# Attention passes with 8 of 13 batches dense instead of 7, table buffers of 272 columns, one-hots kept in a node buffer

## The chip, the core and the metric

The kernel runs on one core of a Trainium2 chip. The core has TensorE (PE, the matrix engine), VectorE (DVE), ScalarE (ACT), GpSimd (POOL, which here issues the row gathers) and SyncE (SP, which issues plain transfers). The engines run their own instruction streams and wait for each other through semaphores. The metric is the device time of one execution in microseconds, the median of three runs; lower is better.

## The reference

Four graph layers run one after the other over one graph of 3125 nodes and 53125 edges (25000 drawn pairs in both directions and one loop per node), sorted by destination. Each layer's result is added to its input and normalised. The change touches the third layer, two graph-attention layers:

```python
def _gat_layer(x, src, dst, edge_attr, W, att_s, att_d, We, att_e, b):
    ...
    h = x @ W
    a_s = h @ att_s
    a_d = h @ att_d
    a_e = ea @ We @ att_e
    alpha = jax.nn.leaky_relu(a_s[src] + a_d[dst] + a_e, NEG_SLOPE)
    m = jax.ops.segment_max(alpha, dst, num_segments=n)
    ex = jnp.exp(alpha - m[dst])
    w = ex / jax.ops.segment_sum(ex, dst, num_segments=n)[dst]
    return jax.ops.segment_sum(w[:, None] * h[src], dst, num_segments=n) + b
```

What matters here is the last line: for each destination node, the weighted sum of the rows `h[src]` of its edges, which arrive in order of `dst`.

## The kernel before

The edges are cut into 104 batches of 512 (`BE`), four columns of 128 each. An attention layer is three phases, each ending in a barrier of all engines: `attend` (scores and weights), `attention_pass` (the weighted sum) and `settle_attention` (division, bias, activation). The function `attention_pass` runs twice, with the node rows `h` in `h_sb` (25 tiles of 128 nodes) and the sums collected in `acc`, feature by node. It handles a batch in one of two ways.

**Dense.** No row is fetched. A batch is two products, each of 256 edges. For a product, DVE makes one-hots of the source node's low part (`make_lo`, L1606, tile `plain`) and of its high part together with the place of the destination (`make_wide`, L1613 and L1614, tiles `wide_a` with 25·12 columns and `wide_b` with 25·16). ACT multiplies the low one-hot with the edge weight (`weigh_lo`, L1501, into `scratch`). PE multiplies the two (`count`, L1554 and L1555), which gives a table of 128 source-lows by 25 tiles by 20 destinations in a PSUM bank. ACT copies it into a wider table in SBUF, `counts`, at a column read from `place_a` (L1531), and DVE adds the one column that adjoining products share (`join`, L1621). When all products of a block are in the table, PE multiplies `h_sb` with it, 25 matmuls (`apply`, L1566), and DVE adds the result to `acc` (`add_dense`, L1637).

**Gathered.** POOL fetches the 512 source rows with four indirect transfers (`gather_row`, L1387) into a ring of 8 batches. DVE makes a one-hot of the destination (`make_hot`, L1600), ACT weights it (`weigh_hot`, L1508), PE does four matmuls of 64 columns (`sum_gathered`, L1577), and DVE adds the window to `acc` (`add`, L1629).

Of every 13 batches the first `AT_DENSE` = 7 are dense and the other 6 gathered. So a block is 14 products, with a table width of 232 columns; there are 8 blocks a pass, of which the last is cut into two halves of 7 products and 120 columns (`A_BLOCKS`), so the list has blocks 0 to 6 and two half blocks 7 and 8. Three tables (`TB`) of `A_COLS` = 240 columns are used in turn. In all a pass has 112 products and 48 gathered batches.

The order is written out by hand and is the same loop on PE, DVE and ACT (`block_steps`): at step n, PE counts product n, then does its share of the 25 `apply` matmuls of the block before, then a gathered batch if `G_AT` has one at n. Block 0 has no table to apply. After the last product come 7 more steps that hold the `apply` of block 8 alone. DVE and ACT work two to three products ahead (`AHEAD`). At a block's first product, DVE and ACT each read the block's places from `place_a` into registers (`loaded_starts`, L825).

POOL issues six gathered batches while `attend` still runs (`EARLY`); in the pass it is held back by the ring (`summed`) and by a pace that follows `counted`. From gathered batch `AUX_FROM` (a third of them) on, it also issues one transfer of `aux_n` for each batch (L1481), 25 in all.

The places are computed once in the prologue. A flag tells whether every product's place fits its table; if one doesn't, a slow general path runs as well (`only_when`). The buffer `cur` holds node rows between layers; during `attention_pass` nothing reads or writes it.

Of the kernel before, what the change touches and what calls it, by code (L numbers as in the profile page):

```python
# [28 lines left out]
BF16 = mybir.dt.bfloat16  # L29
# [4 lines left out]
P = 128  # L34
# [4 lines left out]
UN = 2 * LB  # L39
PAIRS = J // 2  # L40
WP, WA, WB, OFF = 20, 12, 16, 4
NSB, AT_DENSE = 8, 7
BODY = 8
TICKS = UN * PAIRS
CREDIT = 16
# [5 lines left out]
def build_program(nc, a, out):  # L51
# [9 lines left out]
    NT = -(-(N + W) // P)  # L61
# [12 lines left out]
    def sb(name, shape, dt=F32):  # L74
        return ctx.enter_context(nc.sbuf_tensor(name, shape, dt))
# [38 lines left out]
    def flat_of(t):  # L114

        return t[:, :, :].rearrange("p a b -> p (a b)")
# [19 lines left out]
    cur = sb("cur", [P, NT, P])  # L136
# [13 lines left out]
    def cut_blocks(sizes, widths, places):  # L150

        return [(sum(sizes[:k]), size, widths[k], places[k]) for k, size in enumerate(sizes)]

    SBP, ATP, LEAP, REST = PAIRS * SB_BATCHES, PAIRS * AT_DENSE, NSB - 1, 48
    M_BLOCKS = cut_blocks([SBP] * LEAP + [18, SBP - 18], [416] * LEAP + [292, 136], [0] * (LEAP + 1) + [292])
    A_BLOCKS = cut_blocks([ATP] * LEAP + [ATP // 2] * 2, [232] * LEAP + [120] * 2, [0] * (LEAP + 1) + [120])
    LAST = len(M_BLOCKS)
    M_COLS, A_COLS = [max(at + width for _, _, width, at in blocks) for blocks in (M_BLOCKS, A_BLOCKS)]
    assert max(M_COLS, A_COLS) <= 512 and LAST == len(A_BLOCKS)
    place_m, origin_m = sb("place_m", [1, NB * PAIRS], I32), sb("origin_m", [1, LAST], I32)  # L160
# [71 lines left out]
    def prologue():  # L232

        with phase("pro") as (tmp, sem):
# [29 lines left out]
            with nc.Block() as block:  # L264
# [118 lines left out]
                def _(pool):  # L383
# [17 lines left out]
                    heads = first_row.rearrange("a (s c) -> a s c", c=2 * SBP)[:, :, 0:2 * SBP:2]  # L401
                    for kind, (blocks, used, origins, places) in enumerate(((M_BLOCKS, SBP, origin_m, place_m), (A_BLOCKS, ATP, origin_a, place_a))):
                        here = slice(sum(FAR[0:kind]), sum(FAR[0:kind + 1]))
# [190 lines left out]
    def reach(engine, s, n):  # L594

        if n > 0:
            engine.wait_ge(s, n)
# [793 lines left out]
    def attention_pass(l, table, rows, rows_in):  # L1391

        with phase(f"attention{l}") as (sb, sem):
            HB, LR, WR, CR, TB = 4, 4, 3, 4, 3
# [2 lines left out]
            row_at = lo_at + LR * 2 * P  # L1397
            lo = scratch[:, lo_at:row_at].rearrange("p (r c n) -> p r c n", r=LR, c=2)
            pass_row, end_row, carry_row = [scratch[0:1, row_at + k * P:row_at + k * P + n] for k, n in enumerate((NB, NB, NB + 1))]
            plain = sb("plain", [P, LR, 2, P], BF16)  # L1400
            wide_a, wide_b = sb("wide_a", [P, WR, NT * WA]), sb("wide_b", [P, WR, NT * WB])
            counts = sb("counts", [P, TB, NT, A_COLS])
            zero = sb("zero", [P, 1])
            run = seg_max
# [26 lines left out]
            def joined_by(n):  # L1431

                return n + 1 - sum(block[0] <= n for block in A_BLOCKS)

            def adds():

                for k, w, size, n in block_steps(A_BLOCKS):
                    if k >= 2 and w == 2:
# [21 lines left out]
            with nc.Block() as block:  # L1460
# [28 lines left out]
                def _(act):  # L1489
                    def clear(k):  # L1490
                        first, _, width, at = A_BLOCKS[k]
                        reach(act, applied, min(k, NSB - 1) - TB + 1)
                        act.copy(counts[:, home(first), :, at + width - REST:at + width],
                                 zero[:, 0:1].rearrange("p (a b) -> p a b", a=1).broadcast_to([P, NT, REST])).then_inc(cleared, 1)
# [194 lines left out]
    def block_steps(blocks):  # L1689

        for k in range(LAST + 1):
            first, size = blocks[min(k, LAST - 1)][:2]
            for w in range(size):
                yield k, w, size, first + w if k < LAST else None
# [1085 lines left out]
    for l in (1, 2):  # L2780
        with nc.sbuf_tensor(f"ring{l}", [P, RING, J, P], F32) as rows:
            rows_in = [kept_sem(f"rows{l}_in{i}") for i in range(RING)]
            attend(l, x_sb if l == 1 else cur, tables[l], rows, rows_in, a_s, a_d)
            attention_pass(l, tables[l], rows, rows_in)
        if l == 2:
            counts = sb("counts", [P, 2, NT, M_COLS], BF16)
        settle_attention(l, a_s, a_d)
# [29 lines left out]
```

## Time and profile before

| what | us |
|---|---|
| three runs | 2025.25, 2032.47, 2030.72 (median 2030.72) |
| profiled execution | 2032.9 |
| its span, first to last instruction | 2031.0 |
| first attention pass in it | 1076.1 to 1346.5, 270.4 |
| second attention pass in it | 1456.1 to 1727.4, 271.3 |

The page of the profile gives each engine's busy time and share of the span, then groups of instructions by line. A query of the trace can give the same for chosen stretches: the busy time of each engine, the clock that was granted to TensorE as a share of 2.4 GHz, and the transfers. The first `add_dense` of a pass ends what belongs to block 0's table, the next ones come a block apart, so the stretches between them are the blocks of the steady part. In the timeline, instructions of one line that follow each other at once are one row with their count; the difference of two rows' starts is then what the engine spent on all of them.

### The profile page before, as it was taken

What the parts mean: (1) busy time and instruction counts of PE and PEld (TensorE: products, weight loads), DVE (VectorE), ACT (ScalarE), POOL (GpSimd) and SP (SyncE); (2) the same over time, 40 slices, a digit from 0 to 9 for tenths busy, and PEclk for the clock granted to TensorE, in tenths of its full rate; (3) what the DMA queues carried; (4) which work ended last, traced back from release to release, by engine and by line L of the source; (5) the groups of instructions that cost most, each with busy time, mean ns of one, the idle gap of its engine ahead of it and who ended that gap; (6) DMA issues with size and microseconds to landing.
All of it is one profiled execution on the core that took longest, in us unless ns stands there. A gap on an engine that the chain in (4) does not pass through costs nothing. (4 is left out here: it accounts for less than half of the span.)

```text
span 2031.0 us, 43212 instructions
## 1 busy us (share of the span) xinstructions
PE 1712.9 (84%) x13175; PEld 1369.5 (67%) x13175; DVE 1442.9 (71%) x4926; ACT 993.0 (49%) x2598; POOL 982.1 (48%) x998
## 2 busy tenths in 40 slices
PE   6699988888894799999567999967589999299996
PEld 5588877777773666677554878856468888166664
DVE  5788888888885899896666666555766664744656
ACT  2466655555554566564305777631277775411100
POOL 3777777777773000000366777735577775300000
PEclk9899999999996699999668999977699999699998
DMA  6877776677760345454352111107221111344442
GB/s 189 236 211 230 204 224 206 200 224 212 206 194 15 98 160 202 168 200 152 111 144 62 45 42 43 47 14 203 67 66 43 42 42 37 123 163 183 197 163 87
DMA packets 145072, 276.88 MB, mean 136 GB/s; under 512 B 28295, under 2 KB 88333, under 8 KB 141556
## 3 DMA queue, kind: packets, MB, share of 16 engines
q1 hardware_dynamic: 105102, 191.71, 29.2%
q0 software_dynamic: 35456, 79.88, 14.0%
q10 hardware_dynamic: 4278, 2.42, 0.5%
q8 instruction: 114, 1.87, 0.4%
q14 instruction: 122, 1.00, 0.2%
HBM read 228.82 MB, written 45.08 MB: 135 GB/s over the span
## 5 line engine op out<-in xcount | busy, mean ns | idle before, releaser
L1023 POOL DMA_INDIRECT gated_rows<-p_tab,src_idx x416 | 433.9, 1043 | 141.8 <-issue 131.1
L1387 POOL DMA_INDIRECT ring<-table,src_idx x384 | 380.3, 990 | 150.4 <-issue 93.1
L2230 PE MATMUL bank<-counts,mean_xs 128*128 128x416 bf16 (+2 forms) x1350 | 219.5, 321 | 31.7 <-DVE mean_xs L1718 31.7
L1121 ACT ACTIVATE gated_sig<-gated_pre 128x512 f32<-128x512 f32 x208 | 131.2, 631 | 211.3 <-DVE gated_pre L1193 211.3
L1052 PE MATMUL bank<-gated_wide_q,gated_comb 128*128 128x256 f32 x832 | 220.3, 388 | 2.4 <-DMA gated_wide_q<-q_tab 2.4
L2230 PEld LDWEIGHTS bank<-counts,mean_xs 128*128 128x128 bf16 x1350 | 126.2, 98 | 115.9 <-issue 34.0
L1566 PEld LDWEIGHTS bank<-attention_counts,h_sb 128*128 128x128 f32 x900 | 157.5, 190 | 63.6 <-ACT attention_counts L1531 5.1
L1193 DVE TENSOR_TENSOR gated_pre<-bank,gated_rows 128x512 f32<-128x512 f32 x208 | 142.7, 686 | 75.1 <-PE bank L1052 43.1
L1566 PE MATMUL bank<-attention_counts,h_sb 128*128 128x232 f32 (+1 forms) x900 | 191.9, 341 | 3.5 <-DVE attention_counts L1621 3.0
L1555 PE MATMUL bank<-attention_wide_b,scratch 128*128 128x400 f32 x448 | 189.1, 504 | 0.0
L1501 ACT ACTIVATE scratch<-attention_plain,w_c 128x128 f32<-128x128 bf16 x448 | 153.5, 391 | 32.9 <-issue 22.7
L1554 PE MATMUL bank<-attention_wide_a,scratch 128*128 128x300 f32 x448 | 158.5, 436 | 13.1 <-ACT scratch L1501 7.3
L2419 POOL IOTA attend_spare_at<- 128x25 f32 x1 | 0.2, 163 | 337.8 <-POOLq L687 337.8
L1862 ACT CAST mean_counts<-bank 128x500 f32 x208 | 124.9, 601 | 75.9 <-PE bank L1914 66.2
L1052 PEld LDWEIGHTS bank<-gated_wide_q,gated_comb 128*128 128x128 f32 x832 | 151.8, 203 | 14.5 <-issue 2.8
L1531 ACT COPY attention_counts<-bank 128x475 f32 (+1 forms) x224 | 125.9, 562 | 47.6 <-PE bank L1555 43.7
L1508 ACT ACTIVATE scratch<-scratch,w_tab 128x64 f32<-128x64 f32 x384 | 102.2, 336 | 82.9 <-DVE scratch L1600 82.9
L1930 PE MATMUL bank<-mean_counts,mean_xs 128*128 128x416 bf16 (+2 forms) x675 | 136.8, 321 | 0.0
L1621 DVE TENSOR_TENSOR attention_counts<-attention_counts,bank 128x25 f32 x206 | 40.4, 196 | 135.2 <-ACT attention_counts L1531 134.3
L1060 PE MATMUL bank<-ident,gated_silu 128*128 128x128 f32 x416 | 82.8, 281 | 56.3 <-ACT gated_siluT L1126 54.8
L1069 PE MATMUL bank<-gated_w,gated_siluT 128*128 128x128 f32 x832 | 128.0, 277 | 0.0
L1060 PEld LDWEIGHTS bank<-ident,gated_silu 128*128 128x128 f32 x416 | 51.6, 143 | 97.9 <-DVE gated_silu L1199 70.2
(417 smaller groups left out, 4022.3 us busy)
## 6 DMA issues: line engine op xcount, KB each, us to landing
counts<-count_tabs SPq DMA_DIRECT2D x16, 2675.0 KB, 9.6
scratch<-in_edge_attr_dram SPq DMA_DIRECT2D x51, 512.0 KB, 4.0
count_tabs<-mean_counts SPq DMA_DIRECT2D x8, 2675.0 KB, 11.0
gated_relr<-rel_rows SPq DMA_DIRECT2D x104, 128.0 KB
gated_ids<-id_rows SPq DMA_DIRECT2D x26, 512.0 KB
gated_wide_q<-q_tab SPq DMA_DIRECT2D x208, 64.0 KB
attend_hot_lo<-low_hots SPq DMA_DIRECT2D x52, 256.0 KB, 3.9
gated_ea<-in_edge_attr_dram SPq DMA_DIRECT2D x51, 256.0 KB
```

The source lines that it names most:

```text
L1023: pool.indirect_dma_start(out=rows[:, q % TICKS, c, :], out_offset=None, in_=p_tab, in_offset=bass.IndirectOffsetOnAxis(ap=src_idx[:, b, j ...
L1052: mm = pe.matmul(PRE[q % 2][:, c * 2 * P:(c + 1) * 2 * P], comb[:, u, k, c, :], wide_q[:, u, c, :], start=True, stop=True)
L1060: mm = pe.transpose(ST[:, c * P:(c + 1) * P], silu[:, q % 2, c, :], ident[:, :])
L1121: act.activation(flat(sig[:, q % 4, :, :]), flat(pre[:, q % 2, :, :]), ACT.Sigmoid).then_inc(sig_ready, 1)
L1193: dve.tensor_tensor(flat(pre[:, q % 2, :, :]), PRE[q % 2][:, :], flat(rows[:, q % TICKS, :, :]), ALU.add).then_inc(pre_ready, 1)
L1387: pool.indirect_dma_start(out=rows[:, n % RING, j, :], out_offset=None, in_=table, in_offset=bass.IndirectOffsetOnAxis(ap=src_idx[:, gathe ...
L1501: ins = act.activation(lo[:, n % LR, c, :], plain[:, n % LR, c, :], ACT.Copy, scale=w_c[:, b, 2 * k + c:2 * k + c + 1])
L1554: pe.matmul(to[:, :, 0:WA], lo[:, n % LR, 0, :], wide_a[:, n % WR, :], start=True, stop=False, skip_group_check=True)
L1555: pe.matmul(to[:, :, OFF:WP], lo[:, n % LR, 1, :], wide_b[:, n % WR, :], start=False, stop=True, skip_group_check=True).then_inc(counted, 1)
L1566: mm = pe.matmul(BANKS_D[k % 2][:, 0:width], h_sb[:, m, :], counts[:, home(first), m, at:at + width], start=(m == 0), stop=(m == NT - 1), ...
L1930: mm = pe.matmul(BANKS_D[k % 2][:, 0:width], xs[:, m // 3, m % 3, :], counts[:, home(first) % TABS, m // 3, at:at + width], start=(m == 0) ...
L2230: mm = pe.matmul(BANKS_D[q % ND][:, 0:width], xs[l][:, m // 3, m % 3, :], counts[:, s % 2, m // 3, at:at + width], start=(m == 0), stop=(m ...
```

## The change

`AT_DENSE` goes from 7 to 8. So of every 13 batches 8 are dense and 5 gathered: 16 products a block, 128 a pass, and 40 gathered batches a pass in place of 48. The table's width goes from 232 to 264 columns (136 in place of 120 in the half blocks), and its buffer, still three of them, from 240 to 272 columns. The one-hots `plain`, `wide_a` and `wide_b` lose their own buffers and become views of `cur`, with the same shapes and types.

```diff
-NSB, AT_DENSE = 8, 7
+NSB, AT_DENSE = 8, 8
...
-    A_BLOCKS = cut_blocks([ATP] * LEAP + [ATP // 2] * 2, [232] * LEAP + [120] * 2, [0] * (LEAP + 1) + [120])
+    A_BLOCKS = cut_blocks([ATP] * LEAP + [ATP // 2] * 2, [264] * LEAP + [136] * 2, [0] * (LEAP + 1) + [136])
...
-            plain = sb("plain", [P, LR, 2, P], BF16)
-            wide_a, wide_b = sb("wide_a", [P, WR, NT * WA]), sb("wide_b", [P, WR, NT * WB])
+            plain_at = WR * NT * (WA + WB)
+            plain = flat_of(cur)[:, plain_at:plain_at + LR * P].bitcast(BF16).rearrange("p (r c n) -> p r c n", r=LR, c=2)
+            wide_a = flat_of(cur)[:, 0:WR * NT * WA].rearrange("p (r n) -> p r n", r=WR)
+            wide_b = flat_of(cur)[:, WR * NT * WA:WR * NT * (WA + WB)].rearrange("p (r n) -> p r n", r=WR)
```

The order on PE at the start of block 1, before. A product is the rows of `attention_wide_a` and `attention_wide_b`, an `apply` matmul is the row of `attention_counts`, and a gathered batch is the row of `ring`:

```order
L1554 MATMUL bank<-attention_wide_a,scratch 128x25x12
L1555 MATMUL bank<-attention_wide_b,scratch 128x25x16
L1566 MATMUL bank<-attention_counts,h_sb 128x232
L1554 MATMUL bank<-attention_wide_a,scratch 128x25x12
L1555 MATMUL bank<-attention_wide_b,scratch 128x25x16
L1566 MATMUL bank<-attention_counts,h_sb 128x232 x2
L1577 MATMUL bank<-scratch,ring 128x64 x4
```

The same place after the change, where the lines have moved by two and the one-hots are called `cur`:

```order
L1556 MATMUL bank<-cur,scratch 128x25x12
L1557 MATMUL bank<-cur,scratch 128x25x16
L1568 MATMUL bank<-attention_counts,h_sb 128x264
L1556 MATMUL bank<-cur,scratch 128x25x12
L1557 MATMUL bank<-cur,scratch 128x25x16
L1568 MATMUL bank<-attention_counts,h_sb 128x264 x2
L1579 MATMUL bank<-scratch,ring 128x64 x4
```

The two pieces are alike step by step; each `apply` matmul is 32 columns wider, and further on a gathered batch stands after every three or four products where it stood after every two or three.

On POOL, the first gathers of the pass and the first `aux_n` transfers, before:

```order
L1387 DMA ring<-table,src_idx 128x128 x44
L1481 DMA aux_n<-aux_rows,seg_last 128x4
L1387 DMA ring<-table,src_idx 128x128 x4
L1481 DMA aux_n<-aux_rows,seg_last 128x4
L1387 DMA ring<-table,src_idx 128x128 x4
```

After:

```order
L1387 DMA ring<-table,src_idx 128x128 x32
L1483 DMA aux_n<-aux_rows,seg_last 128x4
L1387 DMA ring<-table,src_idx 128x128 x4
L1483 DMA aux_n<-aux_rows,seg_last 128x4
L1387 DMA ring<-table,src_idx 128x128 x4
```

The `aux_n` transfers begin three gathered batches earlier, and behind the last of them 8 gathers are left in place of 28.

## Rows read from the trace of the kernel before

**Rows 1.** The page: the span, then busy time of each engine, share, instructions.

```profile
span 2031.0 us, 43212 instructions
PE 1712.9 (84%) x13175; PEld 1369.5 (67%) x13175; DVE 1442.9 (71%) x4926; ACT 993.0 (49%) x2598; POOL 982.1 (48%) x998
```

**Rows 2.** Stretches of the first pass: start:end, length, busy time and instructions per engine.

```profile
core 0: us, PE busy (x) PEld busy (x) DVE busy (x) ACT busy (x) POOL busy (x), PEclk, DMA share, GB/s
1076.07:1111.70 35.63, 28.69 (x111) 17.64 (x111) 25.12 (x82) 25.56 (x76) 26.21 (x26) 0.91 0.25 71
...
1150.49:1183.70 33.21, 33.13 (x164) 26.73 (x163) 19.95 (x69) 23.38 (x68) 25.29 (x27) 1.00 0.16 44
1183.70:1214.00 30.30, 30.30 (x148) 24.34 (x148) 19.56 (x69) 22.50 (x67) 23.29 (x24) 1.00 0.16 43
```

**Rows 3.** POOL by line, 1150.49 to 1311.56: count, busy, mean ns, idle before.

```profile
L1387 POOL DMA_INDIRECT ring<-table,src_idx x103 | 101.2, 982 | 31.4 <-issue 27.1 <-PE bank L1555 4.0 <-PE bank L1577 0.3
...
L1481 POOL DMA_INDIRECT aux_n<-aux_rows,seg_last x23 | 22.6, 982 | 7.0 <-issue 7.0
```

**Rows 4.** Waits of PE for a gathered row: first pass from block 1, second pass.

```profile
PE bank L1577 <- DMA ring<-table,src_idx: 0.4, 1, 0.4
...
PE bank L1577 <- DMA ring<-table,src_idx: 1.1, 1, 1.1
```

**Rows 5.** Timeline of PE and ACT in block 6: start, length, engine, line, count.

```profile
1684.66 1.34 PE L1566 MATMUL bank<-attention_counts,h_sb 128*128 128x232 f32 x6
...
1685.83 0.67 PE L1554 MATMUL bank<-attention_wide_a,scratch 128*128 128x300 f32 x2
...
1686.34 0.83 PE L1555 MATMUL bank<-attention_wide_b,scratch 128*128 128x400 f32 x2
...
1687.01 1.73 PE L1566 MATMUL bank<-attention_counts,h_sb 128*128 128x232 f32 x8
...
1687.39 0.69 ACT L1501 ACTIVATE scratch<-attention_plain,w_c 128x128 f32<-128x128 bf16 x2
...
1688.58 1.00 PE L1577 MATMUL bank<-scratch,ring 128*128 128x64 f32 x8
...
1689.41 0.72 PE L1554 MATMUL bank<-attention_wide_a,scratch 128*128 128x300 f32 x2
...
1690.64 1.34 PE L1566 MATMUL bank<-attention_counts,h_sb 128*128 128x232 f32 x6
```

**Rows 6.** Timeline of PE, the end of the first pass (half blocks).

```profile
1340.19 5.81 PE L1566 MATMUL bank<-attention_counts,h_sb 128*128 128x120 f32 x50 [0.26 <-issue]
```

**Rows 7.** Timeline of PE in block 0: the starts of six products.

```profile
1097.88 0.72 PE L1554 MATMUL bank<-attention_wide_a,scratch 128*128 128x300 f32 x2
...
1099.74 0.74 PE L1554 MATMUL bank<-attention_wide_a,scratch 128*128 128x300 f32 x2 [0.47 <-issue]
...
1102.19 0.72 PE L1554 MATMUL bank<-attention_wide_a,scratch 128*128 128x300 f32 x2
...
1104.95 0.74 PE L1554 MATMUL bank<-attention_wide_a,scratch 128*128 128x300 f32 x2 [1.37 <-issue]
...
1107.39 0.72 PE L1554 MATMUL bank<-attention_wide_a,scratch 128*128 128x300 f32 x2
...
1108.81 0.74 PE L1554 MATMUL bank<-attention_wide_a,scratch 128*128 128x300 f32 x2
```

**Rows 8.** The reading of places by line: ns min/median/max, first and last start.

```profile
L825 DVEq TENSOR_LOAD <-place_a x16: 1322/2252/3182, 1076.3 to 1683.7; - x16
L825 ACTq TENSOR_LOAD <-place_a x16: 1211/2207/3067, 1078.5 to 1683.0; - x16
```

**Rows 9.** Timeline of PE in block 1 of each pass.

```profile
1115.80 0.74 PE L1554 MATMUL bank<-attention_wide_a,scratch 128*128 128x300 f32 x2 [0.64 <-ACT scratch L1501]
...
1496.24 0.74 PE L1554 MATMUL bank<-attention_wide_a,scratch 128*128 128x300 f32 x2 [0.63 <-ACT scratch L1501]
```

## The prediction

> **What bounds the kernel now.** I read the page first: PE is busy for 1712.9 us of a span of 2031.0, more than any other engine [rows 1]. That is an average over many stages, so the stage that is changed has to be looked at by itself. The two attention passes take 270.4 and 271.3 us. In the steady blocks, between one `add_dense` and the next, PE is busy 33.13 us of 33.21 and 30.30 of 30.30, at a granted clock of 1.00, which is 2.4 GHz; DVE has 20 us of work there and ACT 23 [rows 2]. So nothing that DVE or ACT does is late. POOL is nearer than its busy time shows: from 1150.49 to 1311.56 it issued 103 gathers and 23 `aux_n` transfers, 123.8 us busy, and sat 34.1 us in the pauses of about 0.3 us behind each issue [rows 3]. Together that is 157.9 of 161.1 us, or 1.25 us for each transfer. POOL is about 2% short of being the bound itself, and it did hold PE up, once in each pass, for 0.4 and 1.1 us [rows 4]. So the stage has two nearly full engines, PE with no idle time and POOL with a little, and the change moves work from the second to the first.
>
> Is a busy PE a full PE? The starts say so. Six `apply` matmul instructions take from 1684.66 to 1685.83, 0.195 us each; eight take from 1687.01 to 1688.58, 0.196 each; the next two, of 300 columns, 0.51 us, 0.255 each; two of 400 columns 0.67, 0.335 each [rows 5]. The spacing grows by 0.00083 to 0.00087 us for each column, while the eight instructions of a gathered batch, with 64 columns, start about 0.11 us apart (1.00 us for eight) [rows 5]. So what is below 0.11 us is hidden behind the weight loads, and what is above is columns. From this come the prices, counted from start to start: a product is 0.51 + 0.67 = 1.18 us, an `apply` instruction 0.196 (two instructions make one f32 matmul), a gathered batch 0.83 us (1688.58 to 1689.41) and 0.05 more that the product behind it takes (1689.41 to 1690.64 is 1.23), so 0.88. A check on two neighbouring blocks: 28 x 1.18 + 100 x 0.196 + 12 x 0.88 = 63.2 us, against 33.21 + 30.30 = 63.5 measured [rows 2].
>
> **The change part by part.** First PE in a steady block. It gets two products more (+2.36), one gathered batch less (-0.88), and 50 `apply` instructions of 264 columns in place of 232: 32 x 0.00084 x 50 = +1.34 (1.32 to 1.39 by the two slopes). That is +2.82 us a block, all of it on the path, since PE never waits there. Blocks 1 to 6 make 6 x 2.82 = +16.9 us.
>
> Half blocks 7 and 8 together have two products more (+2.36), one gathered batch less (-0.88) and the wider `apply` of block 6 (+1.34). Their own two `apply` runs go from 120 to 136 columns: now 50 take 5.81 us [rows 6], about 0.113 each, at the floor that the weight loads set; 136 columns at 0.00084 are 0.114, so +0.1 for each run. Together +3.0.
>
> Block 0 is not bound by PE (28.69 busy of 35.63 [rows 2]); a product goes there through DVE, ACT and PE and waits in between. A product without a gathered batch took 1.86 and 1.42 us to the next, one with it 2.45 and 2.44 [rows 7]. Two more products and a gathered batch less: 2 x 1.64 - 0.81 = +2.5, between 1.8 and 3.1 by the single intervals.
>
> The reading of the places changes in kind. It holds DVE for 1.32 to 3.18 us, the median in the middle of the two, so half of the reads are short and half long [rows 8]. A block has 14 numbers, 56 bytes, so every second block starts at an odd multiple of 8 bytes; with 16 numbers, 64 bytes, all blocks start as block 0 does. I take it that all will then be like the short half. The long read at the start of block 1 is the only one that PE sees, since there is no work in reserve behind block 0: 0.64 and 0.63 us [rows 9]. I count -1.3 for both passes. If a read goes by the count of numbers instead, the long one becomes 3.18 x 16/14 = 3.6 us and it is +0.9 for both passes. In the later blocks a longer read would be covered: the weighted one-hot that PE takes at 1689.41 was ready at 1688.08, behind a long read, 1.3 us early [rows 5].
>
> POOL issues 32 gathers less a pass, 40 us by the price above. It is worth only what PE waits for gathers now, 0.4 and 1.1 us: -1.5 for both passes, and nothing at the least. POOL's queue has the `aux_n` transfers in it too, and with them a gathered batch costs it 5 x 1.25 = 6.3 us; PE will ask for one every (31.75 + 2.82) / 5 = 6.9 us, where it now asks every 63.5 / 12 = 5.3 and POOL falls behind. So no wait takes the place of the one that goes.
>
> The one-hots in `cur` I cost at nothing: the same instructions with the same shapes and types, in a buffer that nothing else touches between the barriers of the phase. DVE's and ACT's extra work for two products is hidden behind PE, with 10 us free on each in a block; if that cover went, a product costs ACT about 1.3 us and DVE 1.3. The wider tables cost the copies nothing, since ACT still copies 475 columns and clears 48 per tile. In the prologue the places of 128 products are computed instead of 112, in instructions on one partition; I take nothing.
>
> **The sum.** Two passes: 2 x (2.5 + 16.9 + 3.0) = 44.8, less 1.3, less 1.5: +42.0 us. Against the profiled execution (2031.0 of span, 2032.9 in all) that is 2074.9. The median of the runs is 2.2 lower, so the forecast for the median is 2030.7 + 42 = **2073 us**.
>
> Here a page speaks against this sum. The Trainium skill, "Trainium Kernel Development and Optimization", Performance Expectations, says that the matmuls' busy time is a bad metric, because they are pipelined, and to go by utilisation and the weight loads' share of the time. That share is 24.34 of 30.30 us, 80% [rows 2], and by that rule a fifth of PE would be free. Here the starts, which pipelining does not blur, disagree.
>
> The same skill, "TensorE: Matmul & The Clock Gate", Back-to-back issue gap, gives for a stream of loads and matmuls 81 ns at 128 columns and 131 ns at 512, far less for each column than the rows here. By those figures 32 columns would cost about 4 ns an instruction, by an estimate from that page, and the sum would be about 16 us smaller. The measured 0.196, 0.255 and 0.335 us for 232, 300 and 400 columns decide against it.
>
> **The rivals.** (1) *Columns are free*: the wider `apply` keeps its 0.196 us, because something other than columns sets its spacing. Against it is the slope above; for it, only that a weight load is shown as busy for nearly as long as an `apply` instruction's spacing (24.34 of 30.30 us is 80% for all of them). It takes 14 x 1.34 = 18.8 us away: 2054. (2) *POOL is the bound*, and PE only looks full. Then the 32 transfers that go, 40 us a pass, are the gain, and the time is 2030.7 - 80 = 1951, or something between that and no change. For it: POOL's 98% in the middle of the pass. Against: PE's 63.5 us are its own prices to 0.5%, and PE waited 1.5 us for rows in both passes. It decides from the point at which PE's starts stand further apart than its columns need, which no row shows. (3) *DVE and ACT become late*: a block start with the longer reads eats the 1.3 us in reserve and stalls PE by 1 us or more at seven block starts of each pass. That is 14 to 20 us more, 2087 to 2093. (4) *It does more than it says*: a place doesn't fit the table and the general path runs. On the average of 53125 / 3125 = 17 edges a node, the last of 16 products begins 15 x 256 / 17 = 226 columns in, and 264 - 20 = 244 are allowed. The general path gathers all 104 batches, 416 transfers at 1.25 us, 520 us in each of the two passes and more behind them: over 3000.
>
> **How the numbers follow.** The forecast has 0.87, rival 1 has 0.04, rival 2 has 0.04 (three quarters of it a gain, the rest no difference), rival 3 has 0.04, rival 4 has 0.01. The forecast's own bounds: block 0 is 1.3 us less or more for both passes, the reads and the gather waits may give nothing, or a loss of 0.9 (+3.7 at most), the columns' slope moves it by 0.7, and the runs of before spread from 5.5 below their median to 1.8 above. That is 2065 to 2080, and with a part of rival 3 the range is **2063 to 2083**. A measurement of this kernel can tell about 0.5%, some 10 us, from no change; the forecast is 42 us away. So faster 0.03, within 0.5% 0.02, slower 0.95.
>
> **What would show it.** In the profile after: the stretches between `add_dense` some 34.5 us long on average with PE busy throughout; `apply` instructions 0.22 us apart; POOL with waits for `counted` of several us a block in place of its pauses alone; no wait of PE for a gathered row; reads of places near 1.3 us, all alike. The passes would be about 291 us long. It is wrong if the blocks are shorter than 33 us (columns or products cheaper than their starts say), if PE has idle time at the block starts (rival 3), or if time moves outside the two passes, where nothing of this sum lies.

## The result and the profile after

The changed kernel takes 2067.5 us, the median of eight runs from 2061.3 to 2072.1. Eight runs of the kernel before have a median of 2030.6. The ratio is 1.018, with a 95% interval from 1.0163 to 1.0197: slower by 37 us, where 42 were forecast.

The profiled execution took 2074.0 us, its span 2072.1. Its page, the span and the engines' busy time, to be set beside [rows 1]:

```profile
span 2072.1 us, 43388 instructions
...
PE 1757.8 (85%) x13175; PEld 1383.4 (67%) x13175; DVE 1473.5 (71%) x5022; ACT 1018.5 (49%) x2630; POOL 915.6 (44%) x934
```

PE is 45 us busier and POOL 67 us less. PE's first product and the last run of `apply` matmuls of the first pass, in the timeline (start, length, line, count):

```profile
1080.85 1.37 PE L1556 MATMUL bank<-cur,scratch 128*128 128x300 f32 x2 [2.19 <-ACT scratch L1503]
...
1362.32 6.03 PE L1568 MATMUL bank<-attention_counts,h_sb 128*128 128x136 f32 x50 [0.20 <-issue]
```

From the one to the end of the other are 287.5 us. The same two marks before are 1077.28 and 1346.00 (the end of [rows 6]), 268.7 us. The second pass went from 268.5 to 287.7. So the two passes together took 38.0 us longer, and that is the whole difference of the medians, within 1 us. (The table ahead of the prediction begins the second pass of before 1 us too early: it lasts 270.2 us, like the first.) The profiled execution shows 3 us more outside the passes. They lie in the mean layer's build, an earlier stage that the change doesn't touch: from its first product to its last `apply` it took 301.2 us here and 298.1 in the profile of before. The two versions below that also have 8 dense batches took 294.8 and 298.2 there, so this is spread between executions.

Two steady blocks, from the first `apply` matmul of a block to that of the next (each mark here and below is about 0.1 us ahead of it), first after, then two of before (length, then busy time of each engine, granted clock, transfers):

```profile
core 0: us, PE busy (x) PEld busy (x) DVE busy (x) ACT busy (x) POOL busy (x), PEclk, DMA share, GB/s
...
1150.72:1185.14 34.42, 34.42 (x155) 26.13 (x154) 22.04 (x74) 24.67 (x70) 24.44 (x25) 1.00 0.15 40
1185.14:1219.56 34.42, 34.42 (x155) 26.13 (x154) 22.11 (x74) 24.72 (x70) 24.38 (x25) 1.00 0.14 39
```

```profile
1144.13:1175.76 31.63, 31.63 (x155) 25.50 (x154) 20.16 (x68) 23.02 (x67) 24.12 (x25) 1.00 0.16 43
1175.76:1207.64 31.88, 31.80 (x155) 25.58 (x154) 19.58 (x68) 22.89 (x68) 24.46 (x25) 1.00 0.16 43
```

PE has no pause of more than 0.1 us in them, at a granted clock of 1.00. The blocks cut at `add_dense` in [rows 2] alternated between 30.3 and 33.2 us because that mark is DVE's, and DVE was late in every second block; cut at PE's own first `apply`, they are 31.6 to 31.9. All twelve blocks 1 to 6 of the two passes, in us:

| | block 1 | 2 | 3 | 4 | 5 | 6 |
|---|---|---|---|---|---|---|
| before, first pass | 32.52 | 31.63 | 31.88 | 31.63 | 32.10 | 32.25 |
| before, second pass | 32.52 | 31.62 | 31.87 | 31.62 | 31.88 | 32.96 |
| after, first pass | 34.50 | 34.42 | 34.42 | 34.41 | 34.42 | 34.42 |
| after, second pass | 34.49 | 34.42 | 34.42 | 34.42 | 34.42 | 34.41 |

Within a block, the timeline of PE after, which answers to [rows 5]:

```profile
1186.88 1.05 PE L1568 MATMUL bank<-attention_counts,h_sb 128*128 128x264 f32 x4
1187.77 1.00 PE L1579 MATMUL bank<-scratch,ring 128*128 128x64 f32 x8
1188.61 0.72 PE L1556 MATMUL bank<-cur,scratch 128*128 128x300 f32 x2
1189.17 0.83 PE L1557 MATMUL bank<-cur,scratch 128*128 128x400 f32 x2
1189.84 0.61 PE L1568 MATMUL bank<-attention_counts,h_sb 128*128 128x264 f32 x2
1190.28 0.67 PE L1556 MATMUL bank<-cur,scratch 128*128 128x300 f32 x2
1190.79 0.83 PE L1557 MATMUL bank<-cur,scratch 128*128 128x400 f32 x2
1191.46 1.05 PE L1568 MATMUL bank<-attention_counts,h_sb 128*128 128x264 f32 x4
```

Four `apply` instructions take 0.89 us, 0.2225 each; a product 1.18 (1190.28 to 1191.46); a gathered batch 0.84 and 0.05 that the product behind it takes.

POOL by line from 1157.11 to 1330.54, to be set beside [rows 3], and the reading of places, beside [rows 8]:

```profile
L1387 POOL DMA_INDIRECT ring<-table,src_idx x92 | 90.2, 980 | 40.7 <-PE bank L1557 20.7 <-issue 18.7 <-PE bank L1579 1.2
...
L1483 POOL DMA_INDIRECT aux_n<-aux_rows,seg_last x21 | 20.1, 957 | 6.4 <-issue 6.4
```

```profile
L825 DVEq TENSOR_LOAD <-place_a x16: 1106/1112/1115, 1079.9 to 1720.8; - x16
L825 ACTq TENSOR_LOAD <-place_a x16: 1011/1020/1210, 1082.0 to 1720.1; - x16
```

POOL now waits for PE's count of products, 20.7 us of 173 where it had 4.0 of 161. The reads are all short. And from block 1 to the end of the first pass, these are all the waits of PE that the view lists (releaser, us in total, times, longest):

```profile
PE bank L1568 <- DVE attention_counts L1623: 0.7, 1, 0.7
PE bank L1568 <- issue: 0.2, 1, 0.2
```

No row of `ring` is among them any more, and none in the second pass.

### The profile page after: what moved, and what is told of

Its sections match the earlier page's. It is cut to its first block and busy times, and to the rows that moved or that the text cites. A ratio compares the mean times of both kernels' runs of the same rounds, so it can differ in the third digit from the quotient of the medians.

```text
span 2072.1 us, 43388 instructions
## 1 busy us (share of the span) xinstructions
PE 1757.8 (85%) x13175; PEld 1383.4 (67%) x13175; DVE 1473.5 (71%) x5022; ACT 1018.5 (49%) x2630; POOL 915.6 (44%) x934
## 5 line engine op out<-in xcount | busy, mean ns | idle before, releaser
L1387 POOL DMA_INDIRECT ring<-table,src_idx x320 | 317.0, 991 | 176.5 <-PE bank L1557 78.5
L1568 PE MATMUL bank<-attention_counts,h_sb 128*128 128x264 f32 (+1 forms) x900 | 216.2, 363 | 1.8 <-DVE attention_counts L1623 1.4
L1557 PE MATMUL bank<-cur,scratch 128*128 128x400 f32 x512 | 216.5, 505 | 0.0
L1556 PE MATMUL bank<-cur,scratch 128*128 128x300 f32 x512 | 179.0, 432 | 15.8 <-ACT scratch L1503 15.1
L1533 ACT COPY attention_counts<-bank 128x475 f32 (+1 forms) x256 | 144.2, 563 | 95.1 <-PE bank L1557 86.6
L1503 ACT ACTIVATE scratch<-cur,w_c 128x128 f32<-128x128 bf16 x512 | 175.8, 392 | 19.7 <-DVE cur L1608 12.7
L1623 DVE TENSOR_TENSOR attention_counts<-attention_counts,bank 128x25 f32 x238 | 46.6, 196 | 155.1 <-ACT attention_counts L1533 154.8
L1557 PEld LDWEIGHTS bank<-cur,scratch 128*128 128x128 f32 x512 | 98.4, 192 | 32.8 <-issue 1.3
L1608 DVE TENSOR_TENSOR cur<-lo_iota,src_lo 128x256 bf16<-128x256 bf16 x256 | 107.3, 420 | 13.8 <-ACT scratch L1503 13.8
```

Of the source, the lines that this page charges most:

```text
L1387: pool.indirect_dma_start(out=rows[:, n % RING, j, :], out_offset=None, in_=table, in_offset=bass.IndirectOffsetOnAxis(ap=src_idx[:, gathe ...
L1503: ins = act.activation(lo[:, n % LR, c, :], plain[:, n % LR, c, :], ACT.Copy, scale=w_c[:, b, 2 * k + c:2 * k + c + 1])
L1533: act.copy(counts[:, home(n), :, skip:A_COLS][:, :, bass.ds(values[n % ATP], WP - skip)], frm[:, :, skip:WP]).then_inc(copied, 1)
L1556: pe.matmul(to[:, :, 0:WA], lo[:, n % LR, 0, :], wide_a[:, n % WR, :], start=True, stop=False, skip_group_check=True)
L1557: pe.matmul(to[:, :, OFF:WP], lo[:, n % LR, 1, :], wide_b[:, n % WR, :], start=False, stop=True, skip_group_check=True).then_inc(counted, 1)
L1568: mm = pe.matmul(BANKS_D[k % 2][:, 0:width], h_sb[:, m, :], counts[:, home(first), m, at:at + width], start=(m == 0), stop=(m == NT - 1), ...
```

## The experiments

The theory on trial: in the passes PE is the bound with work that its starts price exactly; POOL is the next bound, close behind; the views of `cur` are free. The rivals are those of the prediction.

**The one-hots alone.**

```diff
-NSB, AT_DENSE = 8, 8
+NSB, AT_DENSE = 8, 7
-    A_BLOCKS = cut_blocks(..., [264] * LEAP + [136] * 2, ... + [136])
+    A_BLOCKS = cut_blocks(..., [232] * LEAP + [120] * 2, ... + [120])
```

(against the changed kernel)

> 7 dense batches and 232 columns as before, but the one-hots as views of cur. My theory: they cost nothing, so no difference from before (within 5 us), and blocks 1 to 6 start 31.6 to 31.9 us apart on PE as before. Rival: the place of the one-hots changes how fast DVE, ACT or PE go over them, which would show as another duration of the lines that make the one-hots (0.42, 0.37, 0.42 us) or of the products' 0.252 and 0.336 us from start to start.

2034.3 us against 2032.3 in the same runs, ratio 1.001 (0.9997 to 1.0023). The one-hots by line on DVE, in four blocks:

```profile
L1616 DVE TENSOR_SCALAR cur<-code_iota,code 128x400 f32<-128x400 f16 x56 | 24.0, 428 | 0.0
L1608 DVE TENSOR_TENSOR cur<-lo_iota,src_lo 128x256 bf16<-128x256 bf16 x56 | 23.6, 421 | 8.7 <-ACT scratch L1503 8.5 <-issue 0.2
L1615 DVE TENSOR_SCALAR cur<-code_iota,code 128x300 f32<-128x300 f16 x56 | 21.5, 384 | 0.0
```

421, 384 and 428 ns are what they took in their own buffers (420, 387 and 426 ns in the same four blocks of before), and the blocks are 31.62 and 31.89 us long. The place of the one-hots costs nothing.

**The columns alone.** Seven dense batches with wider tables. The last 64 columns are cleared in place of 48, so that what the narrower windows leave is empty.

```diff
-NSB, AT_DENSE = 8, 8
+NSB, AT_DENSE = 8, 7
+    REST_A = 64
-                        act.copy(counts[:, home(first), :, at + width - REST:at + width],
+                        act.copy(counts[:, home(first), :, at + width - REST_A:at + width],
```

> 7 dense batches, but tables of 264 columns (136 in the half blocks), of which the last 64 are cleared instead of 48; one-hots in cur. It isolates the columns. My theory: each apply instruction goes from 0.196 to 0.2225 us from start to start, +1.34 us for each of seven whole blocks and 0.2 for the halves, +9.6 us a pass; PE then asks for gathered rows more slowly, so the 2 us a pass that PE waits now shrink: +15 to +19 us in all, about 2047. Rival (columns are free because PE has room): no difference from before.

2046.4 us, ratio 1.0073 (1.0051 to 1.0096), +14 us, a little under the 15 to 19 expected; in the profiled execution the two passes took 17 us longer than in that of before. The two blocks that answer to those above:

```profile
1143.00:1175.95 32.95, 32.95 (x155) 25.50 (x154) 20.18 (x68) 23.53 (x67) 25.09 (x26) 1.00 0.16 41
1175.95:1208.94 32.99, 32.99 (x155) 25.53 (x154) 19.63 (x68) 23.51 (x69) 25.30 (x26) 1.00 0.16 41
```

31.63 becomes 32.95: +1.32 us for 50 instructions with 32 more columns, against 1.34 forecast. It also shows that the quarter of a microsecond by which every second block was longer (31.88) nearly goes once PE has more to do. Rival 1, columns for nothing, falls.

**Eight columns less.**

```diff
-    A_BLOCKS = cut_blocks(..., [264] * LEAP + ...
+    A_BLOCKS = cut_blocks(..., [256] * LEAP + ...
```

> The changed kernel with tables of 256 columns in place of 264 (the half blocks stay at 136). My theory: apply instructions start 0.2155 us apart in place of 0.2225, 350 of them a pass, so 2.4 us a pass less than the changed kernel: 4.8 us less, +32 us against before. Rival (the columns' price comes in steps or not at all): the same as the changed kernel, +37 us.

2065.8 us, ratio 1.016 (1.014 to 1.0181). Beside the changed kernel's 1.018 the intervals overlap, so the times don't decide; the trace does:

```profile
1145.48:1179.57 34.09, 34.09 (x155) 26.17 (x154) 22.16 (x74) 24.58 (x70) 24.40 (x25) 1.00 0.16 40
```

34.42 becomes 34.09 us, -0.33 for 8 x 50 columns, as 8 x 0.00084 x 50 = 0.34 has it. Eight columns are priced like 32; smaller steps weren't tried.

**The other way: six dense batches.**

```diff
-NSB, AT_DENSE = 8, 8
+NSB, AT_DENSE = 8, 6
-    A_BLOCKS = cut_blocks(..., [264] * LEAP + [136] * 2, ... + [136])
+    A_BLOCKS = cut_blocks(..., [200] * LEAP + [104] * 2, ... + [104])
```

> The other way: 6 dense batches of 13, 56 gathered ones a pass, tables of 200 columns. If PE alone sets the pace, as the price list has it, each block loses about 2.8 us and the time falls by some 38 us, to 1993. My theory has POOL as the next bound, 2% away: it now has 200 gathers and 25 other transfers in the pass at 1.26 us, 283 us, and about 16 us of PE behind the last, so a pass takes about 300 us in place of 270: +50 to +60 us, about 2085, with PE waiting for gathered rows for over 30 us a pass.

2089.8 us, ratio 1.0295 (1.0269 to 1.032), +58 us. PE's waits in the first pass from block 1 on, and a stretch as long as one block:

```profile
PE bank L1579 <- DMA ring<-table,src_idx: 31.5, 17, 3.9
```

```profile
1206.10:1250.40 44.30, 34.92 (x158) 26.99 (x157) 18.09 (x62) 21.80 (x65) 33.63 (x36) 0.89 0.18 43
```

The blocks begin at 30.0 and 28.8 us, as PE's prices say (31.63 - 2.8), and grow to 44 once POOL has used up its lead. POOL is busy for 33.6 us of these 44.3, and 36 pauses of about 0.3 us behind its issues are nearly all of the rest. PE now waits for gathered rows, up to 3.9 us at a time, and the granted clock sinks to 0.89 on average of this stretch, from the upper level of 2.4 GHz to the lower of 1.2 and back, so that PE's own work gets longer too. Seven dense batches stand between two bounds: at six POOL is the bound, at eight PE is.

**Half of the gathers, same work on PE.**

```diff
-                        for j in range(J):
+                        for j in range(2):
                             reach(pool, counted, (J * (n - RING + 2) + j) * NDW // (J * NGB))
                             gather_row(pool, table, rows, rows_in, n, j)
...
-                        pe.wait_ge(rows_in[n % RING], 64 * (n // RING + 1))
+                        pe.wait_ge(rows_in[n % RING], 32 * (n // RING + 1))
-                            mm = pe.matmul(BANKS_G[n % 2][:, 0:W], rows[:, n % RING, j, :], hot[:, n % HB, j, :],
+                            mm = pe.matmul(BANKS_G[n % 2][:, 0:W], rows[:, n % RING, j % 2, :], hot[:, n % HB, j, :],
```

(against the kernel before, and `EARLY`'s loop in the same way)

> The kernel before with two row transfers for a gathered batch in place of four; the other two columns multiply the same rows again, so the sums are not the reference's, and all other work is unchanged. It takes half of POOL's gathers away and leaves PE its work. My theory (PE is the bound): only PE's waits for rows go, and the waits that POOL's pace hands on: -2 to -6 us. Rival (POOL sets the pace and PE only looks full): up to 96 transfers of 1.25 us fall away in each pass, tens of us less.

2029.0 us against 2031.2, ratio 0.9981 (0.9965 to 0.9997): -2 us. POOL in the middle of the first pass:

```profile
L1387 POOL DMA_INDIRECT ring<-table,src_idx x56 | 54.8, 979 | 65.3 <-PE bank L1555 60.1 <-issue 5.3
```

POOL sits waiting for PE's count for 60 us of 161 and the blocks stay at 31.62 and 31.88. Rival 2, POOL as the bound of the kernel before, falls: what POOL gives back is worth 2 us there, and its 2% of slack was real.

**The reads made long.** Each block's places begin 8 bytes past a multiple of 16.

```diff
-    place_a, origin_a = sb("place_a", [1, NSB * ATP], I32), ...
+    A_STEP, A_OFF = 20, 2
+    place_a, origin_a = sb("place_a", [1, NSB * A_STEP + A_OFF], I32), ...
-    values = loaded_starts(..., place_a[0:1, n:n + ATP], A_COLS - WP)
+    values = loaded_starts(..., place_a[0:1, n // ATP * A_STEP + A_OFF:n // ATP * A_STEP + A_OFF + ATP], A_COLS - WP)
```

(against the changed kernel; ACT's reads and the copy that fills the table change in the same way)

> The changed kernel, with each block's 16 places starting 8 bytes past a multiple of 16 in memory, where the changed kernel has them all at multiples of 64. If the start's alignment sets the length of the reads, all are long (3.2 to 3.7 us on DVE in place of 1.1). PE should feel it at the start of block 1 alone (0.6 to 1.1 us a pass) and perhaps 0.3 us at others: +1 to +5 us against the changed kernel. Rival (the reserve at a block's start is used up): 1 us or more at every block, +14 us or more. If the number of places sets the length, the reads stay at 1.1 us and so does the time.

2080.8 us, ratio 1.0235 to the kernel before (1.0213 to 1.0257). Beside the changed kernel's 1.018 that is some 11 us more, and not 1 to 5. The reads, PE's waits in the first pass from the end of block 0 on, and a block:

```profile
L827 DVEq TENSOR_LOAD <-place_a x16: 3607/3617/3626, 1076.4 to 1728.2; - x16
```

```profile
PE bank L1558 <- ACT scratch L1505: 2.5, 6, 0.9
```

```profile
1150.42:1185.33 34.91, 34.60 (x155) 26.20 (x154) 21.71 (x74) 24.08 (x69) 24.69 (x25) 1.00 0.16 39
```

The alignment sets the reads, as taken in the prediction: 16 numbers take 1.11 us at a multiple of 64 bytes and 3.62 here. But the cover was overrated. Block 1 loses 1.1 us (34.50 to 35.60) and each later whole block 0.5 (34.42 to 34.91), with a wait of 0.3 us at its start, and block 0, which begins with a read, goes from 35.5 and 35.7 to 37.6 and 37.1. Over both passes that is 10.7 us, about what the two ratios give.

**The reads made short in the kernel before.**

```diff
+    A_STEP, A_OFF = 16, 0
-    place_a, origin_a = sb("place_a", [1, NSB * ATP], I32), ...
+    place_a, origin_a = sb("place_a", [1, NSB * A_STEP + A_OFF], I32), ...
...
```

(against the kernel before; the reads and the copy that fills the table as in the run above)

> The kernel before, with each block's 14 places starting at a multiple of 64 bytes (two words left empty behind each). If alignment sets the reads, the long half (3.17 us) becomes like the short half (1.33) and PE's waits at block starts go, 0.64 us at block 1 and what hides at blocks 3, 5 and 7: -2 to -5 us in all. If the number of places or something else sets them, no change in the reads. It also shows what block 0 gains when the read at its end is short.

2028.6 us, ratio 0.9983 (0.9969 to 0.9998). The reads, then a block without waits, block 6, and the wait in it:

```profile
L827 DVEq TENSOR_LOAD <-place_a x16: 1325/1328/1339, 1074.5 to 1680.2; - x16
```

```profile
1172.40:1204.03 31.63, 31.63 (x155) 25.51 (x154) 20.00 (x68) 23.36 (x68) 24.20 (x25) 1.00 0.17 43
1267.28:1300.21 32.93, 31.88 (x155) 25.43 (x154) 20.18 (x68) 23.32 (x68) 25.01 (x27) 1.00 0.17 43
```

```profile
PE bank L1579 <- DMA ring<-table,src_idx: 1.0, 1, 1.0
```

Blocks 1 to 5 are now 31.62 to 31.70 us, so the reads had cost PE 0.8 us at block 1 and 0.25 at blocks 3 and 5, 1.3 us a pass. PE arrives earlier at block 6 and waits there 1.0 us for rows, in both passes. Before, these waits were 0.4 and 1.1 us [rows 4]: POOL takes little back. Blocks 1 to 6 are 0.9 us shorter in the first pass and 1.3 in the second, 2.2 us together, and the medians are 2.5 apart. Block 0 is as long as before (33.79 and 34.47, where it was 34.46 and 33.79).

**A version that beats both.** The mean layer's build reads its places in the same way, 26 to a block, so half of its reads are long too. First both tables aligned, with all else as before:

```diff
+    M_STEP = 28
-    place_m, origin_m = sb("place_m", [1, NB * PAIRS], I32), ...
+    place_m, origin_m = sb("place_m", [1, NSB * M_STEP], I32), ...
```

> The kernel before with the places of the attention tables and those of the mean layer's build both aligned, tables of 232 columns. It splits the gain of the version with 224 columns. My theory: the build is 286 to 289 us from first product to last apply as there (before: 297.9), the passes are like those of the run with aligned attention places alone (267 to 268 us), so 9 to 12 us less than before, about 2021. Rival (the gain came from the narrower tables): 2 to 4 us less, 2028.

2021.9 us against 2028.8 in the same runs, ratio 0.996 (0.9947 to 0.9974): 6.9 us less, where 9 to 12 were expected; the interval, 5.3 to 10.8 us, reaches into that. The reads of the build, of before and of this version:

```profile
L825 ACTq TENSOR_LOAD <-place_m x8: 1922/3744/5592, 660.5 to 915.8; - x8
```

```profile
L828 ACTq TENSOR_LOAD <-place_m x8: 1924/1933/1946, 656.1 to 902.7; - x8
```

The build's stretch, from its first product to its last `apply`, in the same order:

```profile
664.90:962.90 298.00, 280.32 (x2130) 208.16 (x2129) 263.23 (x1395) 180.64 (x310) 0.00 (x0) 0.94 0.46 161
```

```profile
660.55:948.90 288.35, 273.45 (x2131) 202.31 (x2129) 262.58 (x1395) 181.09 (x310) 0.00 (x0) 0.97 0.47 166
```

What ACT waited for ahead of its copies there, behind the long reads before (20.6 us, four times) and now:

```profile
ACT h_sb L1868 <- issue: 20.6, 4, 5.4
```

```profile
ACT h_sb L1871 <- issue: 1.7, 1, 1.7
```

In the profiles of the nine kernels here with long reads in the build it takes 294.8 to 301.2 us, in the three with short ones (this and the next two) 286.7 to 291.0. The granted clock has a part in this: it is 0.97 here against 0.94 before. The last version below has 0.94 too and takes 291.0 us, 7 less than before at the same clock. Then tables of 224 columns in place of 232 on top:

```diff
-    A_BLOCKS = cut_blocks(..., [232] * LEAP + [120] * 2, ... + [120])
+    A_BLOCKS = cut_blocks(..., [224] * LEAP + [112] * 2, ... + [112])
```

> A version meant to beat both: 7 dense batches, the attention places aligned as in the run before, the places of the mean layer's build as well (28 words a block for 26 places), and tables of 224 columns in place of 232 (112 in the half blocks). My theory: -2.3 us a pass for 8 columns of 350 apply instructions, -2 to -5 us for the attention reads, and -2 to -6 us in the mean layer's build, where four reads of 5.5 us become 1.9 and PE stands still for about 1.5 us at block starts: -8 to -15 us against before. Rival: the columns fall away from PE, but POOL, 2% from the bound, then sets the pace and hands them back as waits for rows, and only the build gains: -2 to -6 us.

2020.3 us against 2031.2, ratio 0.9946 (0.9925 to 0.9967). Blocks 2 to 5 are 31.29 us, 0.33 less as the column price says, but block 6 is 33.84 and 34.08, with waits for rows of 2.0 and 2.2 us, where it was 32.9 with 232 columns. So of 2.3 us that the columns give in a pass, about 1 stays. Most of the gain is the build's: in the profiles it is 11.4 us shorter than before, the two passes together 4.5. The last run tried to let POOL catch up:

```diff
-            AUX_FROM = NGB // 3
+            AUX_FROM = NGB // 4
```

> The version with 224 columns and all places aligned, with the auxiliary transfers on POOL starting at gathered batch 12 in place of 16. There PE waits 2.0 and 2.2 us in block 6 for gathered rows, since POOL falls behind while it issues 25 auxiliary transfers between the gathers. If POOL has slack ahead of batch 16 (the pace by counted products holds it back there), starting them earlier leaves POOL more batches to catch up and the waits shrink by 1 to 2 us a pass: 0 to -4 us against the version without. Rival (POOL is short of time over the whole pass): the same wait at another place, no difference.

2020.5 us against 2028.8, ratio 0.9957 (0.9944 to 0.9969). PE's listed waits for rows are 1.3 and 1.8 us in place of 2.0 and 2.2, but the passes are no shorter: 266.1 and 267.6 us, where they were 266.1 and 266.6. In the second one, block 6 takes 34.8 us: behind a wait of 1.4 us the granted clock fell, to 0.95 on average of the block. So the rival holds, and POOL is short of time over the whole pass. The three versions can't be told apart by their times; all three are faster than both kernels, and the one with 232 columns has the most room in its tables.

## Why the prediction was right, and where it was off

The forecast of 2073 us was 5.5 too high, and the 42.0 us of its sum stand against 38.0 in the two passes. Term by term, both passes together:

| term | forecast | measured |
|---|---|---|
| blocks 1 to 6, PE's work | +33.8 | 12 x (34.42 - 31.63) = +33.5 |
| half blocks and end | +6.0 | +6.3 |
| block 0 | +5.0 | 1.0 + 1.9 = +2.9 |
| waits that go | -2.8 | -4.8 |

**PE as the bound, and its prices.** Right, to 1%. The prices were taken from start to start, and the runs with changed columns confirm them: 1.32 and 0.33 us where 1.34 and 0.34 were expected. The two rules of the Trainium skill that were weighed against the rows would both have misled here. By the Trainium skill, "Trainium Kernel Development and Optimization", Performance Expectations, the weight loads' share is what to go by, and with 80% a fifth of PE would have been free. With wider tables alone the loads' busy time stayed at 25.50 us, and the block grew by the full 1.32. And the cheap columns of the Trainium skill, "TensorE: Matmul & The Clock Gate", Back-to-back issue gap (50 ns for 384, by the difference of its two figures), did not appear in this kernel's f32 matmuls: 32 columns cost 26.5 ns an instruction.

**Block 0** was sized too high, by 1 us a pass. The working added two products at a mean of 1.64 us and took away a gathered batch at 0.81. It left out an interval that [rows 7] show: from 1102.19 to 1104.95, 2.76 us without a gathered batch. With it the same working gives +3.6, still further off, so single intervals don't price this block. And it left out the wait at the block's end, before the first `apply`: 1.51 us before, in both passes, and after the change

```profile
1116.34 0.68 PE L1568 MATMUL bank<-attention_counts,h_sb 128*128 128x264 f32 x2 [0.70 <-DVE attention_counts L1623]
```

in both passes too. That is 0.8 us less, where the forecast was 1.5 us too high in the first pass and 0.6 in the second. A gathered batch now comes after every three or four products, so ACT and DVE are less behind when the block ends; that reason fits the order but wasn't tried by itself, so the cause stays open. Four versions with 7 dense batches and 232 columns have block 0 at 33.8 to 34.5 us in their eight passes, two with 8 have 35.4 to 35.7.

**The reads.** That 16 numbers would make all reads short was right, by the reason given: alignment. The step that failed is the cover, and with it the term that the reads were given. The 1.3 us in reserve were read from a stretch that the rows' heading calls block 6 [rows 5], but that is half block 7, where PE has 25 `apply` matmuls for 7 products; in a whole block it has them for 14 and reaches the next product sooner. There the reserve is about nothing: blocks 3 and 5 lost 0.25 us each, mostly in waits too short to be listed, and with all reads long each later block lost 0.5. The same 0.25 us is what the check of the prices on two neighbouring blocks lacked (63.2 for 63.5). So more waits went than counted (-4.8 for -2.8): about 2.6 us by the reads, forecast as 1.3, and 2.2 by POOL's rows, forecast as 1.5. Had the reads stayed long, rival 3 would have come in part, at half the size of a stall that it gave.

**POOL.** That PE's waits for rows are worth next to nothing was right: about 2.2 us for both passes. How near it is shows on the other side: of what narrower tables give PE, POOL takes more than half.

## What to carry to other kernels

Where two engines are both nearly full, price the work by the starts of the bound one and check the sum against a whole block before trusting it; then moving work to that engine costs its full price, whatever the other gains. Ask of every gain on the bound engine how much the next bound leaves of it. A reserve has to be read in the same kind of block in which it is to be spent.

## What the hardware showed that was not expected

Reading a row of numbers into an engine's registers depends on where the row starts. On DVE 14 numbers took 1.33 us at a multiple of 16 bytes and 3.17 at 8 past one, 16 numbers 1.11 and 3.62. On ACT 26 numbers took 1.93 and 5.55. By the long cases that is 0.21 to 0.23 us for each number, by the short ones 0.07 to 0.10. From a multiple of 16 bytes, 14 numbers took longer than 16. Our estimate from these figures is a read of four numbers at a time there, at about 0.28 us, and of one at a time for what is left over or starts elsewhere; no run tried this by itself. Two empty words behind each row of the table took the long cases away, and the mean layer's build became 7 us shorter at the same granted clock.

With six dense batches, PE's waits of up to 3.9 us for rows brought the average granted clock over a block's length to 0.89, where it was 1.00 with PE kept busy.
